# Graph attention with layer norm: v of the first tile, the first logits and the turning of group 1 moved within the opening stage

### What is the reference?

```python
output = jnp.einsum('bni,io->bno', x, weight)
q = jnp.einsum('bni,io->bno', x, wq)
k = jnp.einsum('bni,io->bno', x, wk)
alpha = jnp.einsum('bno,bmo->bnm', q, k)
alpha = jnp.maximum(alpha, 0.0) * (adj != 0)
alpha = jax.nn.softmax(alpha, axis=1)
x = _layernorm(x + jnp.einsum('bnm,bmo->bno', alpha, output), axis=-1)
```

### Which lines change?

TensorE does tile 0's v in four chunks between those of the other tiles and the turning of wq, ahead of M's product; v's banks must all be evicted before z of group 0 starts. The logits of group 0 go chunk by chunk (chunk outside, tile inside), each chunk waiting for its own part of z. On VectorE the two halves of group 1's x are turned between the parts of M, ahead of M's sums. ScalarE splits them first in the first step, and takes the sums of M and x between the parts of z. GpSimd first makes all four sums of group 1, then its low parts, then the low parts of the sums.

```diff
-        FIRST_UNITS = (... (3, 1), (1, 2), (2, 2), (3, 2), (1, 3), (2, 3), (3, 3))
-        TURN_WQ_AFTER = (3, 2)
+        FIRST_UNITS = (... (3, 1), (1, 2), (2, 2), (3, 2), (0, 0), (0, 1),
+                       (0, 2), (1, 3), (2, 3), (3, 3), (0, 3))
+        TURN_WQ_AFTER = {(0, 0): (0, 1), (0, 1): (2, 3)}
...
# TensorE
+            def first_logits():
+                pe.wait_ge(m_kept, H)
+                for c in range(C):
+                    pe.wait_ge(first_z_low, c + 1)
+                    for r in range(R):
+                        rows = slice(r * P, (r + 1) * P)
+                        nc.tensor.matmul(raw_logits[:, r], zT[:, c, HIGH, rows], xT[:, 0, c, :, rows],
+                                         start=(c == 0 and r % H == 0), stop=False, skip_group_check=True)
+                        mm = nc.tensor.matmul(raw_logits[:, r, HIGH], zT[:, c, LOW, rows], xT[:, 0, c, HIGH, rows],
+                                              start=False, stop=(c == C - 1), skip_group_check=True)
+                mm.then_inc(logits_ready, 1)
...
             def first_step():
+                pe.wait_ge(v_low, R)
                 for i in range(C):
-                    if i > 0:
-                        pe.wait_ge(v_low, i)
...
-                pe.wait_ge(first_z_low, 1)
-                v_tile(0, 0, FIRST_V_BANK)
-                logits_of(0, 0, first=True)
+                first_logits()
...
# ScalarE, opening: tile_part(0, 3) moved ahead of the w sums, v's fourth part behind the third
...
# ScalarE, first step
+                    turn_part(0)
+                    turn_part(1)
+                    first_z_part(0)
                     m_sums_part(0)
-                    first_z_part(0)
                     m_sums_part(1)
                     first_z_part(1)
+                    t_parts(T_ORDER[0:2])
                     first_z_part(2)
-                    turn_part(0)
-                    turn_part(1)
+                    t_parts(T_ORDER[2:4])
                     first_z_part(3)
-                    v_part(g, FIRST_TILES[3], 3)
-                    t_parts(T_ORDER[0:2])
                     keep(g + 1, 0, 1)
-                    t_parts(T_ORDER[2:3])
...
# VectorE, opening
             turn_tile(0, x_tile0_loaded)
+            tile_part(0, 3)
             add_w()
...
-            tile_part(0, 3)
-            for j in range(C - 1):
-                m_part(j)
+            v_part(0, FIRST_TILES[3], 3)
+            m_part(0)
+            m_part(1)
             w_sum_part(0)
+            turn_half(0, 0, True)
+            m_part(2)
+            turn_half(0, 1, True)
             w_sum_part(1)
-            m_part(C - 1)
+            m_part(3)
...
# VectorE, first step
                     add_m(k)
                 for k in range(H):
                     m_sums_part(k)
-                turn_half(0, 0, True)
-                first_z_part(0)
-                turn_half(0, 1, True)
-                for i in range(1, C - 1):
+                for i in range(C - 1):
                     first_z_part(i)
                 w_sum_part(2)
+                turn_links(0, 0, 0)
                 first_z_part(C - 1)
-                turn_links(0, 0, 0)
                 w_sum_part(3)
-                v_part(0, FIRST_TILES[3], 3)
...
# GpSimd, first step (the two turn_low stood ahead of it)
                 if first:
-                    for i in (0, 1, 2):
+                    pool.wait_ge(turned, halves_before(1) + 2)
+                    for i in range(R):
                         add_t(g + 1, i, first)
-                    for i in T_ORDER[0:3]:
+                    turn_lows()
+                    for i in T_ORDER:
                         t_part(g + 1, i)
-                    add_t(g + 1, 3, first)
-                    t_part(g + 1, 3)
                     return
```

More of the change, by code:

```diff
@@ L231, in two_rows @@
             return flat.rearrange("p (j n) -> p j n", n=W)
-        FIRST_UNITS = ((1, 0), (1, 1), (2, 0), (2, 1), (3, 0), (3, 1), (1, 2), (2, 2), (3, 2), (1, 3), (2, 3), (3, 3))
-        TURN_WQ_AFTER = (3, 2)
+        FIRST_UNITS = ((1, 0), (1, 1), (2, 0), (2, 1), (3, 0), (3, 1), (1, 2), (2, 2), (3, 2), (0, 0), (0, 1),
+                       (0, 2), (1, 3), (2, 3), (3, 3), (0, 3))
+        TURN_WQ_AFTER = {(0, 0): (0, 1), (0, 1): (2, 3)}
         END_BANKS = (attended[0], attended[1], product[0], product[1], attended[0])
@@ L388, in z_product, with v_tile @@
                 mm.then_inc(z_done, 1)
-            def v_tile(slot, r, banks=V_BANK):
-                split_product(two_rows(product[banks[r]][:]), lambda c, s: xT[:, slot, c, s, r * P:(r + 1) * P],
+            def v_tile(slot, r):
+                split_product(two_rows(product[V_BANK[r]][:]), lambda c, s: xT[:, slot, c, s, r * P:(r + 1) * P],
                               w_rows_of).then_inc(v_ready, 1)
@@ L405, in v_product, with logits_of @@
                 mm.then_inc(v_done, 1)
-            def logits_of(g, slot, first=False, tiles=range(R)):
+            def first_logits():
[9 more added lines that the diff above has]
+                mm.then_inc(logits_ready, 1)
+            def logits_of(g, slot, tiles=range(R)):
                 for r in tiles:
[L409 to L413, removed]
+                    if r % H == 0:
                         pe.wait_ge(z_low, 2 * (g - 1) + r // H + 1)
@@ L477, in _ @@
                 if c == 0:
-                    pe.wait_ge(tile_low, r)
+                    pe.wait_ge(tile_low, FIRST_TILES.index(r) + 1)
                 if c < H:
@@ L486, in _ @@
                     mm.then_inc(v_ready, 1)
-                if (r, c) == TURN_WQ_AFTER:
+                if (r, c) in TURN_WQ_AFTER:
                     pe.wait_ge(identity_ready, 2)
-                    for j in range(C):
+                    for j in TURN_WQ_AFTER[r, c]:
                         turn_wq(j)
@@ L495, in _ @@
                               lambda c, s: wqT[:, c, s, :]).then_inc(m_ready, 1)
-            pe.wait_ge(tile_low, R)
             def first_left(c, i, s):
@@ L702, in _ @@
             w_part(3)
-            for n in range(3):
-                w_sum_part(n)
+            tile_part(0, 3)
+            w_sum_part(0)
+            w_sum_part(1)
             wq_part(0)
             wk_part(0)
-            for j in range(1, C):
-                wq_part(j)
+            wq_part(1)
+            w_sum_part(2)
+            wq_part(2)
+            wq_part(3)
             v_part(0, FIRST_TILES[0], 0)
@@ L711, in _ @@
             wk_part(1)
-            v_part(0, FIRST_TILES[1], 1)
-            v_part(0, FIRST_TILES[2], 2)
+            for n in range(1, R):
+                v_part(0, FIRST_TILES[n], n)
             wk_part(2)
             wk_part(3)
-            tile_part(0, 3)
             for j in range(H):
@@ L834, in step @@
                 blocks_part(g)
-                if first:
-                    t_parts(T_ORDER[3:4])
                 if second:
@@ L1058, in blocks_part, with turn_half @@
                                             ALU.subtract).then_inc(blocks_low, 1)
+            def turn_half(g, h, first=False):
+                dve.wait_ge(x_quads_loaded, 16 * C * (g + 1))
+                if first:
+                    dve.wait_ge(tile_low, R)
+                else:
+                    dve.wait_ge(t_added, 4 * g)
+                turn(halves_before(g + 1) + h, h, x_quads[:], first)
             turn_tile(1, x_tile1_loaded)
@@ L1313, in step, with turn_lows @@
             def step(g, half, slot, first=False, second=False, third=False, last=False):
-                if not last and not second:
+                def turn_lows():
                     for h in range(2):
@@ L1335, in step @@
                 if first:
-                    for i in (0, 1, 2):
+                    pool.wait_ge(turned, halves_before(1) + 2)
+                    for i in range(R):
                         add_t(g + 1, i, first)
-                    for i in T_ORDER[0:3]:
+                    turn_lows()
+                    for i in T_ORDER:
                         t_part(g + 1, i)
-                    add_t(g + 1, 3, first)
-                    t_part(g + 1, 3)
                     return
+                if not last:
+                    turn_lows()
                 added_part(g, 0, 1, 0, 0)
```

### What does the profiler show before the change?

How to read it: one execution, slowest core, us unless ns; L and a number is a source line. 1 busy time by engine, 2 the same in 40 slices (tenths; PEclk the granted TensorE clock), 3 DMA queues, 4 the chain that set the end, 5 groups by cost and what they waited for, 6 DMA issues and landing times.

```text
span 461.8 us, 9294 instructions
## 1 busy us (share of the span) xinstructions
PE 450.6 (98%) x3343; PEld 429.8 (93%) x3343; DVE 336.9 (73%) x618; ACT 263.3 (57%) x443; POOL 327.4 (71%) x292
## 2 busy tenths in 40 slices
PE   7999999999999999999999999999999999999994
PEld 6788998999999999999999999999999999999973
DVE  4889798767768676776876677677767767766766
ACT  4645444766573746566483756648375674737342
POOL 1103979788879697787969778787978778796213
PEclk9999999999999999999999999999999999999998
DMA  8943341686280726336081734508063540402222
GB/s 204 241 124 74 109 94 23 145 219 207 48 232 9 203 83 165 120 69 211 4 243 40 182 102 88 195 18 249 19 182 102 116 168 0 182 1 102 81 92 92
DMA packets 72806, 55.88 MB, mean 121 GB/s; under 512 B 20560, under 2 KB 55376, under 8 KB 72784
## 3 DMA queue, kind: packets, MB, share of 16 engines
q1 hardware_dynamic: 72336, 55.20, 43.6%
q10 hardware_dynamic: 448, 0.39, 0.3%
HBM read 38.80 MB, written 16.78 MB: 120 GB/s over the span
## 4 chain that ended last, share of the span: by engine, by line
PE 90%; POOL 3%; SPq 2%; DMA 1%; ACT 1%; DVE 1%; issue 0%; POOLq 0%; DVEq 0%; ACTq 0%
PE product L366 58%; PE attended L366 9%; PE attended L456 9%; PE raw_logits L419 9%; PE raw_logits L421 3%; DMA x_sb<-in_L_gnn_wq 1%; PE raw_logits L366 1%; POOL xT L1259 1%; SPq L249 1%; POOL t_raw L1306 1%; ACT x_sb L687 1%; SPq L253 1%; SPq L286 0%; PE attended L439 0%; POOL t_split L1310 0%
## 5 line engine op out<-in xcount | busy, mean ns | idle before, releaser
L1259 POOL TENSOR_TENSOR xT<-halfT,xT 128x1024 fp32r<-128x1024 f32 x30 | 72.2, 2428 | 62.5 <-ACT xT L603 62.5
L366 PE MATMUL product<-w_split,xT 128*128 128x256 f32 (+1 forms) x624 | 98.0, 307 | 0.6 <-DVE xT L868 0.6
L1310 POOL TENSOR_TENSOR t_split<-t_raw,t_split 128x512 fp32r<-128x512 f32 x60 | 77.2, 1301 | 28.9 <-ACT t_split L661 28.9
L366 PEld LDWEIGHTS product<-w_split,xT 128*128 128x128 f32 x624 | 86.2, 190 | 6.2 <-DVE xT L868 1.1
L366 PE MATMUL product<-t_split,m_split 128*128 128x256 f32 x720 | 91.2, 283 | 0.5 <-POOL t_split L1310 0.5
L366 PEld LDWEIGHTS product<-t_split,m_split 128*128 128x128 f32 x720 | 89.4, 192 | 1.9 <-issue 0.6
L366 PE MATMUL product<-xT,m_split 128*128 128x256 f32 (+1 forms) x588 | 80.7, 292 | 0.0
L366 PEld LDWEIGHTS product<-xT,m_split 128*128 128x128 f32 x588 | 76.9, 191 | 3.2
L984 DVE TENSOR_TENSOR x_sb<-attended,x_sb 128x512 f32<-128x512 f32 x60 | 39.7, 683 | 34.2 <-PE attended L456 34.0
L419 PE MATMUL raw_logits<-xT,zT 128*128 128x256 f32 x256 | 60.9, 329 | 0.0
L421 PE MATMUL raw_logits<-xT,zT 128*128 128x128 f32 x256 | 57.0, 223 | 0.0
(11 more groups left out here) (106 smaller groups left out, 724.3 us busy)
## 6 DMA issues: line engine op xcount, KB each, us to landing
x_sb<-in_x SPq DMA_DIRECT2D x16, 1024.0 KB, 5.1
x_quads<-in_x SPq DMA_DIRECT2D x60, 256.0 KB, 4.5
out<-x_sb SPq DMA_DIRECT2D x15, 1024.0 KB, 4.4
adj_sb<-in_adj SPq DMA_DIRECT2D x128, 16.0 KB, 1.8
t_raw<-in_L_gnn_wk SPq DMA_DIRECT2D x16, 64.0 KB, 4.0
x_sb<-in_L_gnn_wq SPq DMA_DIRECT2D x2, 512.0 KB, 6.0
out<-x_sb SPq DMA_DIRECT2D x4, 256.0 KB, 2.0
x_sb<-in_L_gnn_weight SPq DMA_DIRECT2D x6, 128.0 KB, 3.8
```

What stands on the lines that cost most here:

```text
L366: mm = nc.tensor.matmul(bank, stationary(c, s), moving(c, t), start=(starts and c == 0 and s == t), stop=(c == last and s == LOW), skip_gr ...
L1259: nc.gpsimd.tensor_tensor(xT[:, slot, h * H:(h + 1) * H, LOW, :], halfT[:, h], xT[:, slot, h * H:(h + 1) * H, HIGH, :].bitcast(F32), ALU.s ...
L1310: nc.gpsimd.tensor_tensor(t_split[:, i, :, LOW, :], t_raw[:, i], t_split[:, i, :, HIGH, :].bitcast(F32), ALU.subtract).then_inc(t_low, 1)
```

### How fast was the old version?

| what | before |
|---|---|
| time, median of 3 runs | 463.46 us (463.24 to 464.05) |
| the profiled execution: its own time, its span | 463.69 us, 461.8 us |
| busy share of the span: PE, DVE, ACT, POOL | 98%, 73%, 57%, 71% |
| TensorE's share of the chain that ended last | 90% |
| M's product, its start on PE | 20.84 us |
| z of group 0, its start on PE | 31.72 us |
| GpSimd's sums of x (t_raw), 128x512, one | 1.29 us |
| VectorE's sums of M, 128x256, eight of them, one | 0.42 us |

### Faster or slower?

Run time went up by 0.57%.

The changed kernel takes 466.19 us (465.12 to 467.81, 6 runs) against 463.6 us of the kernel before (463.24 to 464.05, 6 runs). The ratio is 1.0057, with a 95% interval of 1.0043 to 1.007: slower by 2.6 us. The profiled execution took 466.21 us and has a span of 464.3 us (461.8 before).

The account below looks back on a forecast made before the run. The prediction took TensorE to bound the kernel and summed -1.35 us (three waits removed) + 4.1 (z's first low part late) + 0.6 (chunk 3) = +3.35 us, giving 466.8 us, range 463.8 to 468.4.

Parts of the forecast that it names:

- TensorE bounds the kernel, so a wait in the opening stage moves the end: First stage: a microsecond of TensorE's waiting there was claimed to move the kernel's end by as much.
- Three waits go, 0.26 and 0.64 us for wq and 0.45 for t_split: TensorE's first stage: moved v product fills both wq waits, t_split is ready earlier; -1.35 us in all.
- VectorE's subtractions of two SBUF operands take turns with GpSimd: M's sums: GpSimd, starting near 33.5 us, makes such subtractions wait for its running instruction; 2.17 us against 0.65 seen before.
- z's first low part 4.1 us late: Ahead of group 0's logits: VectorE writes z's first low part near 48.5 us, costing TensorE +4.1 us.
- 15.2 us for the two engines' turns: Ahead of z's first low part: VectorE's and GpSimd's instructions, taken in turn, need about 4.8 + 10.4 us.
- Tile 0's product is missed as filler: Ahead of group 0's logits: tile 0's v product no longer stands there to fill TensorE's wait; no size of its own.
- Chunk 3 costs 0.6 us more: Group 0's logits: z's chunk 3, behind another w sum on VectorE, may cost +0.6 us more.
- The softmax stays under the five products that cover it: After group 0's logits: the softmax should stay hidden under the five products covering it today; no cost.
- A lower clock after the stall would add to the time: TensorE after a stall of 4 us: a lower clock would add time; no size given, not in the sum.
- The way to the other side, that VectorE gets through between GpSimd's instructions: M's sums: VectorE gets through, z's low parts come in time, three waits go; 462.1 us, chance of faster 0.13.

### Why was the prediction right, and which terms were off?

The main cause: the change starts GpSimd at 33.4 us instead of 41.7, on top of VectorE's sums of M, and VectorE's subtractions of two SBUF operands then wait for GpSimd. The low part of the first chunk of z (z comes in four chunks, 0 to 3) was there at 46.89 us, TensorE waited 3.0 us for it ahead of the logits, and these ran 1.55 us longer at the lower clock behind that wait. With GpSimd alone held back until M's sums were done, nothing else altered, the same subtractions went from 0.58 and 1.50 us to 0.42 each, and the wait of 3.0 us ahead of the logits was gone, with 0.3 us left within them; the time stayed at 466.33 us, since GpSimd, now late, made TensorE wait 2.5 us elsewhere. With GpSimd also taking x's low parts ahead of its sums, and ScalarE the sums' high parts behind all parts of z, the kernel took 463.46 us, the time of the kernel before (463.43 beside it).

Point by point:

- *TensorE bounds the kernel, so a wait in the opening stage moves the end.* Right: the first attended products are 2.52 us late, the last matmuls of the kernel 2.44.
- *Three waits go, 0.26 and 0.64 us for wq and 0.45 for t_split.* All three are absent after the change. That the moved v product is what removes the two for wq is not shown: with tile 0's v put back behind z they were absent as well, in an execution where wq's transfers took 5.0 us instead of 6.0. The first products waited 0.18 us more for tile 2's low part (0.83 against 0.65), in a part that the change leaves alone and where the other runs waited 0.7 to 1.5.
- *VectorE's subtractions of two SBUF operands take turns with GpSimd.* Right, and it decides the sign. In the changed kernel the sums with both operands in SBUF took 0.58 and 1.50 us, their neighbours of the same size with one operand in PSUM 0.42. GpSimd gave way in turn: its four low parts of t_split took 6.86 us, and 5.01 where it was held back until M's sums were done.
- The Trainium skill, page "SBUF — State Buffer", section "Who interferes with whom", has the rule in general: a VectorE instruction with two SBUF inputs contends with a GpSimd instruction that reads SBUF, and one with at most one SBUF input, outside its two-port performance modes, doesn't. The trace agrees: 0.42 us beside 1.50 us for the two kinds.
- *z's first low part 4.1 us late.* Right in kind, the term was too large: the wait was 3.0 us. The low part came at 46.89 us, not 48.5, and z ended near 44.06, not 44.4. The forecast's 15.2 us for the two engines' turns put a GpSimd sum and a VectorE sum at 1.71 us (1.29 + 0.42), where a pair took 1.49 (four of GpSimd's, with VectorE's between them, from 33.41 to 39.37). It counted VectorE's w sum (0.65 us) as a turn of its own, but that was issued before GpSimd began and ran at once. It took 2.6 us for each of GpSimd's low parts, a figure from a stretch where they too were held up; where nothing held them two took 4.76. It left out z's own low part, 0.65 us, which goes the other way.
- *Tile 0's product is missed as filler.* It would have filled nothing: with it put back behind z, and the logits tile by tile, it waited 3.2 us itself for z's low part, as its bank holds z's first chunk, and the kernel took 468.7 us.
- *Chunk 3 costs 0.6 us more.* Missed: no such wait is in the trace. Chunk 3's low part came at 50.17 us, while TensorE, at the lower clock, reached chunk 3 only at 51.20. At the full clock, with 0.95 us a chunk as for chunk 0, it would have got there near 49.9 and waited 0.3 us (an estimate), so the lower clock hid that.
- *The softmax stays under the five products that cover it.* Right: its last result was written at 58.77 us, and the attended products started at 59.59 without a wait.
- *A lower clock after the stall would add to the time.* It was named but not put in the sum, and it was worth 1.55 us. That the total came out near (a loss of 3.35 us forecast, 2.6 measured) is partly luck, two sizes cancelling: 4.1 + 0.6 forecast stands against 3.0 + 1.55 measured.
- *The way to the other side, that VectorE gets through between GpSimd's instructions.* It did get a turn after each GpSimd instruction, but no more than that: from the start of M's sums to z's first low part it took 12.4 us, and 6.0 with GpSimd held.

Why no arrangement tried gained: behind M's product GpSimd has some 10 us of work for group 1 (four sums, two low parts) and more for t_split, and TensorE reaches group 1 some 14.5 us after M's product ends. Started early, GpSimd holds up M's sums; started after them, it is late itself: with only v moved ahead and the logits by chunk TensorE waited 0.5 + 2.5 us for GpSimd, and 466.14 us was the time. In the best order tried, 1.40 us of wait for t_split was left in place of the 0.45 before, and that takes back most of the 1.35 us by which TensorE came to group 1 earlier.

### What carries over to other kernels?

Before moving GpSimd's work into an "idle" stretch, list VectorE's instructions there that read two SBUF operands: each may wait for a whole GpSimd instruction, and what stands behind them in VectorE's queue is late by the sum. Work for the next stage belongs behind the chain that feeds TensorE now, in every queue that it passes: with casts of GpSimd's sums ahead of it, ScalarE made z's third high part at 48.43 us, and at 41.53 with them behind it. And where several kernels take the same time, look at which row holds the wait, not at the total: with the whole change, with GpSimd held besides, and with only v and the logits moved, TensorE waited for z's low part, for x's low parts and for t_split, and the times were 466.2, 466.3 and 466.1 us.

### What did the runs show of the hardware?

A stall of TensorE cost more than its length. Behind waits of 2.5 to 3.2 us the granted clock went to 0.50 for some microseconds, and the work behind the wait took 1.5 to 1.6 us longer each time: in the changed kernel the logits 5.28 against 3.73, with GpSimd held until M's sums were done a product of group 1 4.63 against 3.09, with only v and the logits moved the products on t_split 6.03 against 4.48, with v put back behind z the v product 4.43 against 2.88. Behind the wait of 3.9 us, with GpSimd held and x's low parts ahead of its sums, it cost more: the second half of the logits took 3.71 us (49.78 to 53.49), twice the 1.87 that is half of 3.73, and the product after it 3.97 against 3.09, some 2.7 us in all. Behind the wait of 1.40 us, in the order that lost nothing, the clock stayed at 1.00, and the products on t_split took 4.55 us. In that kernel and in the kernel before no stretch of 1 us is below the full clock until the last 4 us of the span.

That the fall follows a stall of this length in every execution is not shown. With GpSimd held until M's sums were done, one execution of five had a mean granted clock of 0.996 and took 464.58 us; the other four had 0.992 to 0.994 and took 466.29 to 466.56 us.
